# A transformer block's projection, its attention's operand tiles and its hand-over rounds: one cast on another engine, tiles filled in another block, stages in another order

## Chip, cores and metric

One core of one Trainium2 chip runs the whole program in one launch. The metric is the device time in microseconds (us), the median over executions.

## The reference, cut to what matters

Two layers, each an adaptive layer norm, a token mixer and a feed-forward part, over `x` of shape (4, 1024, 128). The change lies in the first layer. Its queries and keys are a linear map, a rotary turn and a gelu; each of the 16 heads has 8 channels; the attention is causal; behind it come the output map, a gate, a residual and the routing of 32 experts, of which each token takes 8.

```python
h = _layernorm(x, axis=-1) * (1 + ca) + sa
x = x + ga * _L0_attn_ref(h, ...)      # q, k = gelu(rope(h @ w + b)), softmax(q k / sqrt(8)) v @ wo + bo
h = _layernorm(x, axis=-1) * (1 + cb) + sb
x = x + gb * _L0_ffn_ref(h, ...)       # sigmoid(h @ Wr + br), top 8 of 32, experts
```

## The kernel before, in words

The 4096 tokens are worked in eight chunks of 512 columns (`CH`, `NCH`). The program is a row of blocks, and every engine finishes a block before any of them starts the next. Within a block each engine follows its own written order, and semaphores join them. Nothing is scheduled by a planner.

**`project`** (L348 to L492) makes queries and keys for a chunk c and stores them in DRAM (`qk_parts`), each float32 value as three bf16 pieces whose sum is the value.

- PE multiplies (L387, L392, L377).
- DVE adds the bias and multiplies by cosine and sine (L413 and L415, twice each, sources in PSUM), then adds the two halves (L419, `add`).
- ACT takes the gelu (L451) and casts it to the first piece (L458, `cut[0]`).
- POOL subtracts the piece from the value (L471, `left[0]`); DVE casts the rest to the second piece (L425, `cut[1]`).
- POOL subtracts again (L476, `left[1]`); ACT casts what is left to the third piece (L438, `cut[2]`).
- SP sends each piece to DRAM (L488), seven transfers a chunk.

In its round c, ACT does: `ckv` gelu of c (L446), gelu of c, third cast of c-2, first cast of c, copy of the values of c-1 (L461). DVE does the turn and add of c, then the second cast of c-1. POOL does the first subtraction of c, then the second of c-1. `rest` has two buffers.

**`attend`** (L501 to L882) loads from `qk_parts` into `q_rows` and `k_rows`, two buffers each. Rows that no load fills must hold 0 in `q_rows` and 1 in `k_rows`. DVE sets them at the block's start (L819, L820), and SP's first load waits for all four fills:

```python
sp.wait_ge(ones_set, 4)
for it in range(2):
    for part in range(2):
        load(it, it, part)
```

**`hand_over`** (L885 to L1145) is a pipeline over the chunks. Its helper `rounds` calls a list of (how many rounds behind, stage) for each engine:

```python
for i in range(NCH + 6):
    for behind, stage in stages:
        if 0 <= i - behind < NCH:
            stage(i - behind)
```

PE: `turn` (L941) transposes the attention's output, `map_out` (L949) is the output map, `turn_back` (L956) transposes it to tokens, `turn_x` (L966) transposes the normed rows, `logits` (L976) is the router, `turn_routes` (L986) transposes the routing weights. DVE: `add` (L1090) to the residual, `measure` (L1095) and `collect` (L1113) mean and variance, `move` (L1100, L1106) norms half of the rows, `bias` (L1118) and `choose` (L1124 to L1142) pick the experts. ACT: `copy` (L997), `gate` (L1007), `high` (L1020) norms the other half, `keep` (L1035) scales into `hT`, `affinity` (L1012) is the sigmoid, `keep_routes` (L1026, L1028) stores the weights. POOL: `deviation` (L1054, L1056) makes the inverse deviation from `collect`'s result, which `move` and `high` need, and `cut` (L1065 to L1071) splits the weights for `turn_routes`.

Of the kernel before, what the change touches and what calls it, by code (L numbers as in the profile page):

```python
# [17 lines left out]
BF = mybir.dt.bfloat16  # L18
# [19 lines left out]
G0 = 4  # L38
# [291 lines left out]
def first_layer(nc, dram, g):  # L330

    parts = nc.dram_tensor("qk_parts", [2, H0, 4, HD0, TOK], BF, kind="Internal").ap()
    with ExitStack() as ctx:
# [3 lines left out]
        project(nc, g, parts, v_tok)  # L337
        attend(nc, g, parts, v_tok, o_tok)
# [7 lines left out]
def project(nc, g, parts, v_tok):  # L346
# [3 lines left out]
    with ExitStack() as ctx:  # L350
# [7 lines left out]
        rest = pair("rest", [P, 2, CH])  # L358
# [8 lines left out]
        with nc.Block() as block:  # L367
# [30 lines left out]
            def _(dve):  # L398
                for side in range(2):
                    nc.vector.memset(ckv[side][32:33, :], 1.0).then_inc(ones_set, 1)  # L400
                dve.wait_ge(g["l0a_loaded"], 16)
                for c in range(NCH + 1):
                    if c < NCH:
                        part, out = c % (S // CH), straight[c % 2]
                        cos = w[:, L0A.at["cos"][0] + part * CH:L0A.at["cos"][0] + (part + 1) * CH]
                        sin = w[:, L0A.at["sin"][0] + part * CH:L0A.at["sin"][0] + (part + 1) * CH]
                        if c >= 2:
                            dve.wait_ge(gelu_ready, c - 1)
                        if c:
                            dve.wait_ge(rot_step, 5 * c)  # L410
                        for k, n in enumerate(("bqr", "bkr")):
                            dve.wait_ge(proj_ready, 2 * c + k + 1)
                            nc.vector.scalar_tensor_tensor(out[:, k, :], ps[:, 2 * k, :], L0A(w, n), cos,  # L413
                                                           ALU.add, ALU.mult).then_inc(rot_step, 1)
                            nc.vector.scalar_tensor_tensor(turned[:, k, :], ps[:, 2 * k + 1, :], L0A(w, n + "_rot"),  # L415
                                                           sin, ALU.add, ALU.mult).then_inc(rot_step, 1)
                            dve.wait_ge(rot_step, 5 * c + 2 * k + 2)
                            dve.sem_inc(pair_read, 1)
                        nc.vector.tensor_tensor(out[:, :, :], out[:, :, :], turned[:, :, :], ALU.add).then_inc(rot_step, 1)  # L419
                    if c:  # L420
                        side = (c - 1) % 2
                        dve.wait_ge(left[0], c)
                        if c >= 3:
                            dve.wait_ge(stored[side][1], (c - 1) // 2 * STORES[1])
# [2072 lines left out]
```

## Time and profile before

| | us |
|---|---|
| runs of the kernel | 2718.63, 2719.28, 2724.11 (median 2719.28) |
| the profiled execution, its own time | 2724.92 |
| its span | 2723.1 |
| busy in the span: PE, DVE, ACT, POOL | 2322.0, 1906.2, 1343.7, 1006.3 |
| projection's block, about | 31.4 to 103.75 |
| attention's block, about | 103.75 to 661.9 |
| hand-over's block, about | 661.9 to 746.3 |

The table is read from the top down: the profile is one execution, 1.8 us longer than its span and 5.6 us above the median. Busy time is a sum of instructions; where it stands in the span decides what it is worth. The blocks' bounds are where the engines' first instructions of each block stand in the timeline.

### The profile page before, as it was taken

To read this page: it belongs to the slowest core of one execution; us is meant where nothing else is said; L and a number is where in the kernel's file an instruction comes from. 1 tells how busy PE (TensorE), PEld (TensorE's weight loads), DVE (VectorE), ACT (ScalarE), POOL (GpSimd) and SP (SyncE) were. 2 spreads that over 40 slices of the span, in tenths; PEclk is the share of its full clock that TensorE was granted. 3 is DMA by queue.
4 is the path that set the end of the run, shared out by engine and by line. 5 is a ranking of instruction groups with operands and counts; after the bars stand their busy time and mean duration, and the time that the engine had idled before them with its cause. 6 is when DMAs were issued, how large, how long until landed. Compare 5 with 4: busy or idle time off the path is not lost. (4 is left out here: it accounts for less than half of the span.)

```text
span 2723.1 us, 45585 instructions
## 1 busy us (share of the span) xinstructions
PE 2322.0 (85%) x14170; PEld 1163.8 (43%) x14170; DVE 1906.2 (70%) x2979; ACT 1343.7 (49%) x2916; POOL 1006.3 (37%) x911
## 2 busy tenths in 40 slices
PE   7399999998699999985877777768999797999887
PEld 3144444443444344331232323224666543666643
DVE  6787777773444444477998888967888535888833
ACT  4266666666422222237555454545666423666632
POOL 4411111112400000036666666656666324666511
PEclk9699999999599999987999999988999898999989
DMA  4300000000000000000000000010111000111101
GB/s 156 91 16 28 24 26 28 24 25 1 12 0 0 0 0 0 0 1 0 0 0 1 0 0 0 0 66 20 29 31 31 21 0 12 30 29 29 29 5 31
DMA packets 45034, 54.23 MB, mean 20 GB/s; under 512 B 8400, under 2 KB 36048, under 8 KB 44496
## 3 DMA queue, kind: packets, MB, share of 16 engines
q1 hardware_dynamic: 44880, 52.26, 7.0%
q8 instruction: 86, 1.41, 0.2%
q14 instruction: 68, 0.56, 0.1%
HBM read 25.63 MB, written 9.44 MB: 13 GB/s over the span
## 5 line engine op out<-in xcount | busy, mean ns | idle before, releaser
L832 DVE TENSOR_REDUCE at_pm<-ps 128x1 f32<-128x512 f32 (+3 forms) x768 | 383.9, 551 | 106.0 <-PE ps L662 67.4
L798 ACT ACTIVATE at_p<-ps 128x512 f32<-128x512 f32 (+3 forms) x768 | 336.3, 489 | 178.9 <-PE ps L684 126.4
L1679 POOL TENSOR_TENSOR sc_seen<-hT 128x1024 f32<-128x1024 f32 x128 | 301.0, 2352 | 185.9 <-DVE hT L1735 156.9
L1735 DVE TENSOR_TENSOR_SCAN hT<-sc_decay,ps 128x1024 f32<-128x1024 f32 x128 | 292.6, 2286 | 18.9 <-ACT sc_decay L1643 12.3
L1580 PE MATMUL ps<-sc_seen,ident 128*128 128x512 f32 x512 | 263.5, 639 | 37.1 <-POOL sc_seen L1679 27.5
L662 PE MATMUL ps<-at_k,at_q 125*128 125x512 bf16 (+3 forms) x768 | 251.4, 330 | 42.4 <-DMA at_k<-qk_parts 33.9
L681 PE MATMUL ps<-at_q,at_k 128*128 128x512 bf16 (+3 forms) x768 | 247.1, 327 | 3.0 <-ACT at_p L798 2.4
L1279 ACT ACTIVATE mi_gate<-ps,w_odd 128x512 f32<-128x512 f32 (+1 forms) x136 | 93.6, 688 | 312.5 <-PE ps L1228 296.2
L1648 ACT ACTIVATE hT<-ps 128x1024 f32<-128x1024 f32 x128 | 131.1, 1024 | 219.9 <-POOL sc_seen L1679 129.8
L2056 ACT ACTIVATE la_p<-ps,la_nm 128x128 f32<-128x128 f32 x512 | 182.5, 382 | 113.5 <-DVE la_nm L2114 113.5
L1304 DVE SCALAR_TENSOR_TENSOR mi_up<-ps,w_odd,mi_gate 128x512 f32<-128x512 f32 x128 | 96.0, 750 | 173.1 <-ACT mi_gate L1279 173.1
L1570 PE MATMUL ps<-ss_bc,ss_sel 96*128 96x512 bf16 (+1 forms) x508 | 137.5, 393 | 75.9 <-DVE ps L1730 66.3
L1902 POOL TENSOR_TENSOR la_rn<-la_rn,la_pw 128x16 f32<-128x16 f32 x64 | 187.6, 2931 | 5.3
L1730 DVE TENSOR_TENSOR ps<-sc_drive,ps 128x1024 f32<-128x1024 f32 x128 | 157.3, 1229 | 25.6 <-PE ps L1570 16.2
L628 POOL CAST at_mp<-at_mr 16x128 bf16<-16x128 f32 x32 | 9.1, 284 | 440.1 <-ACT at_mr L783 440.1
L697 PE MATMUL ps<-at_p,at_v 128*32 128x512 f32 (+3 forms) x1536 | 163.4, 498 | 7.0 <-ACT at_oT L776 5.4
L1580 PEld LDWEIGHTS ps<-sc_seen,ident 128*128 128x128 f32 x512 | 92.2, 197 | 157.4 <-POOL sc_seen L1679 88.8
L1962 PE MATMUL ps<-w_odd,la_hs 128*128 128x512 f32 x256 | 136.9, 660 | 26.1 <-DVE la_t L2142 16.7
L1643 ACT ACTIVATE sc_decay<-w_odd,ss_a 128x1024 f32<-128x1024 f32 (+1 forms) x128 | 146.6, 1146 | 19.1 <-DVE hT L1735 16.1
L238 POOL MEMSET n2power<- 128x32 f32 x1 | 0.1, 126 | 417.0 <-POOLq L1218 417.0
L1894 POOL TENSOR_TENSOR la_t<-la_t 128x1024 f32<-128x1024 f32 x64 | 150.7, 2355 | 0.0
L1240 PE MATMUL ps<-mi_prod,w_odd 128*128 128x512 f32 x256 | 132.4, 598 | 4.7 <-DVE mi_prod L1308 4.7
(297 smaller groups left out, 4897.2 us busy)
## 6 DMA issues: line engine op xcount, KB each, us to landing
la_vs<-la_v SPq DMA_DIRECT2D x128, 128.0 KB, 2.3
qk_parts<-pj_piece SPq DMA_DIRECT2D x56, 128.0 KB, 2.4
w_odd<-in_w_l1f SPq DMA_DIRECT2D x1, 4361.0 KB, 13.9
at_k<-qk_parts SPq DMA_DIRECT2D x32, 128.0 KB
w_odd<-in_w_l0f SPq DMA_DIRECT2D x1, 3313.5 KB, 16.1
at_q<-qk_parts SPq DMA_DIRECT2D x32, 96.0 KB
resid<-in_x SPq DMA_DIRECT2D x4, 512.0 KB, 7.1
at_q<-qk_parts SPq DMA_DIRECT2D x32, 64.0 KB
```

The costliest lines, as they stand in the source:

```text
L662: last = nc.tensor.matmul(ps[:, bank, 0:n], q_rows[side][0:FULL, c, h, (qt % TPC) * P:(qt % TPC + 1) * P], k_rows[side][0:FULL, h, k0:k0 + ...
L681: last = nc.tensor.matmul(ps[:, bank, 0:n], k_rows[side][:, h, kt * P:(kt + 1) * P], q_rows[side][:, c, h, q0 - c * CH:CH], start=True, st ...
L697: last = nc.tensor.matmul(ps[32 * h:32 * h + 32, BANK_PV, lo:CH], values[side][:, kt, h, :], probs[pv_of(c, kt) % 3][:, h, lo:CH], start=( ...
L798: nc.scalar.activation(probs[pv_of(c, kt) % 3][:, h, lo:CH], ps[:, BANK_S2 + u % RING, 0:CH - lo], ACT.Exp, scale=HD0 ** -0.5).then_inc(p_ ...
L832: nc.vector.tensor_reduce(part_max[side][:, c, h * TPC + qt % TPC, k0 // CH:k0 // CH + 1], ps[:, BANK_S1 + u % SCORES, 0:n], axis=AX.X, op ...
L1580: last = nc.tensor.matmul(ps[:, BANK_Y + c, :], g["ident"][:, :], seen[n % 2][:, c * CH:(c + 1) * CH], start=(n == 0), stop=(n == NS - 1))
L1679: nc.gpsimd.tensor_tensor(seen[n % 2][:, :], state[n % 2], c_rows[n % 2], ALU.mult).then_inc(weighed, 1)
L1730: nc.vector.tensor_tensor(flat(BANK_PUSH), drive[half][:, :], flat(BANK_B), ALU.mult).then_inc(pushed, 1)
L1735: nc.vector.tensor_tensor_scan(state[n % 2], decay[n % 2][:, :], flat(BANK_PUSH), 0.0, ALU.mult, ALU.add).then_inc(scanned, 1)
L1894: nc.gpsimd.tensor_tensor(straight[:, :], straight[:, :], turned[:, :], ALU.add).then_inc(joined, 1)
L1902: nc.gpsimd.tensor_tensor(rnorm[:, :], rnorm[:, :], power[:, :], ALU.pow).then_inc(rn_step, 1)
L2056: nc.scalar.activation(probs[n % 2][:, r, p, :], ps[:, BANK_S + r, p * KEYS:(p + 1) * KEYS], ACT.Exp, bias=neg_max[n % 2][:, r, p:p + 1], ...
```

## The change

Three edits.

1. In `project`, the second cast moves from DVE (L425, `tensor_copy`) to ACT (a new helper `middle_part`, an activation with Copy). ACT's round c becomes: `ckv` gelu of c, gelu of c, second cast of c-1, first cast of c, third cast of c-2, copy of the values of c-1. `rest` has three buffers, and POOL's first subtraction of c waits, from c = 3, until the third cast of c-3 is made.
2. `q_rows` and `k_rows` are allocated around both blocks. They are filled in `project`: `k_rows[0]` by DVE ahead of its chunks, the other three by POOL ahead of its chunks. SP's first load in `attend` waits for `rows_set` in place of `ones_set`, on the same count of 4.
3. In `hand_over`, the lists of `rounds` are in another order for PE, ACT and DVE. Every stage keeps its distance in rounds.

```diff
@@ first_layer
-        project(nc, g, parts, v_tok)
-        attend(nc, g, parts, v_tok, o_tok)
+        with ExitStack() as inner:
+            q_rows = [inner.enter_context(nc.sbuf_tensor(f"at_q{i}", [P, 2, G0, CH], BF)) for i in range(2)]
+            k_rows = [inner.enter_context(nc.sbuf_tensor(f"at_k{i}", [P, G0, S], BF)) for i in range(2)]
+            rows_set = take_semaphore(nc, g, "at_rows_set")
+            project(nc, g, parts, v_tok, q_rows, k_rows, rows_set)
+            attend(nc, g, parts, v_tok, o_tok, q_rows, k_rows, rows_set)
@@ project
-        rest = pair("rest", [P, 2, CH])
+        rest = [sb(f"rest{i}", [P, 2, CH]) for i in range(3)]
@@ project, vector
+                nc.vector.memset(k_rows[0][:, :, :], 1.0).then_inc(rows_set, 1)
                 dve.wait_ge(g["l0a_loaded"], 16)
...
-                        dve.wait_ge(left[0], c)
-                        if c >= 3:
-                            dve.wait_ge(stored[side][1], (c - 1) // 2 * STORES[1])
-                        nc.vector.tensor_copy(piece[side][1][:, :, :], rest[side][:, :, :]).then_inc(cut[1], 1)
@@ project, scalar
+                def middle_part(c):
+                    side = c % 2
+                    act.wait_ge(left[0], c + 1)
+                    if c >= 2:
+                        act.wait_ge(stored[side][1], c // 2 * STORES[1])
+                    nc.scalar.activation(piece[side][1][:, :, :], rest[c % 3][:, :, :], ACT.Copy).then_inc(cut[1], 1)
...
-                    if c >= 2:
-                        last_part(c - 2)
+                    if 0 < c <= NCH:
+                        middle_part(c - 1)
                     if c < NCH:
                         act.wait_ge(gelu_ready, c + 1)
                         if c >= 2:
                             act.wait_ge(stored[side][0], c // 2 * STORES[0])
                         nc.scalar.activation(piece[side][0][:, :, :], act_out[side][:, :, :], ACT.Copy).then_inc(cut[0], 1)
+                    if c >= 2:
+                        last_part(c - 2)
@@ project, gpsimd
+                for side in range(2):
+                    nc.gpsimd.memset(q_rows[side][:, :, :, :], 0.0).then_inc(rows_set, 1)
+                nc.gpsimd.memset(k_rows[1][:, :, :], 1.0).then_inc(rows_set, 1)
                 for c in range(NCH + 1):
                     if c < NCH:
                         side = c % 2
 
                         pool.wait_ge(cut[0], c + 1)
-                        nc.gpsimd.tensor_tensor(rest[side][:, :, :], act_out[side][:, :, :], piece[side][0][:, :, :],
+                        if c >= 3:
+                            pool.wait_ge(cut[2], c - 2)
+                        nc.gpsimd.tensor_tensor(rest[c % 3][:, :, :], act_out[side][:, :, :], piece[side][0][:, :, :],
                                                 ALU.subtract).then_inc(left[0], 1)
@@ attend
-                sp.wait_ge(ones_set, 4)
+                sp.wait_ge(rows_set, 4)
...
-                for side in range(2):
-
-                    nc.vector.memset(q_rows[side][:, :, :, :], 0.0).then_inc(ones_set, 1)
-                    nc.vector.memset(k_rows[side][:, :, :], 1.0).then_inc(ones_set, 1)
@@ hand_over, tensor
-                rounds(((0, turn), (1, map_out), (2, turn_back), (3, turn_x), (4, logits), (6, turn_routes)))
+                rounds(((2, turn_back), (3, turn_x), (4, logits), (0, turn), (1, map_out), (6, turn_routes)))
@@ hand_over, scalar
-                rounds(((0, copy), (1, gate), (5, affinity), (3, high), (6, keep_routes), (3, keep)))
+                rounds(((3, high), (5, affinity), (3, keep), (0, copy), (1, gate), (6, keep_routes)))
@@ hand_over, vector
-                rounds(((2, add), (2, measure), (3, move), (2, collect), (4, bias), (5, choose)))
+                rounds(((3, move), (2, add), (2, measure), (4, bias), (2, collect), (5, choose)))
```

Where the instructions stand, in three places. In the projection, one of ACT's middle rounds, from one `ckv` gelu to the copy of the values, before:

```order
L446 ACTIVATE pj_ckv<-ps,w_even 32x512
L451 ACTIVATE pj_act<-pj_straight 128x1024
L438 ACTIVATE pj_piece<-pj_rest 128x1024
L458 ACTIVATE pj_piece<-pj_act 128x1024
L461 ACTIVATE ca_v<-ps 128x512
```

and now:

```order
L455 ACTIVATE pj_ckv<-ps,w_even 32x512
L460 ACTIVATE pj_act<-pj_straight 128x1024
L443 ACTIVATE pj_piece<-pj_rest 128x1024
L467 ACTIVATE pj_piece<-pj_act 128x1024
L436 ACTIVATE pj_piece<-pj_rest 128x1024
L447 ACTIVATE ca_v<-ps 128x512
```

The third cast (L438, now L436) moved behind the first one, and the second cast (L443) stands where it was.

In the hand-over, a full round of PE (the names are those of the stages' operands: `ca_o` is read by `turn`, `ho_oT` by `map_out`, `ho_z` by `turn_back`, `ho_xh` by `turn_x`, `hT` by `logits`, `ho_spread` by `turn_routes`), before:

```order
L941 MATMUL ps<-ident,ca_o 128x128 x4
L949 MATMUL ps<-ho_oT,w_even 128x512
L956 MATMUL ps<-ident,ho_z 128x128 x4
L966 MATMUL ps<-ident,ho_xh 128x128 x4
L976 MATMUL ps<-w_odd,hT 128x32 x4
L986 MATMUL ps<-ident,ho_spread 128x128 x4
```

and now:

```order
L964 MATMUL ps<-ident,ho_z 128x128 x4
L974 MATMUL ps<-ident,ho_xh 128x128 x4
L984 MATMUL ps<-w_odd,hT 128x32 x4
L949 MATMUL ps<-ident,ca_o 128x128 x4
L957 MATMUL ps<-ho_oT,w_even 128x512
L994 MATMUL ps<-ident,ho_spread 128x128 x4
```

`turn_back` opens the round in place of `turn`, so `turn` and `map_out` now stand between `logits` of one chunk and `turn_back` of another.

The same round on DVE, without `choose`, before:

```order
L1090 TENSOR_TENSOR resid<-resid,ps 128x512
L1095 BN_STATS ho_stats<-resid 128x6 x4
L1100 SCALAR_TENSOR_TENSOR ho_offset<-ho_mv,ho_rstd 128x4
L1106 TENSOR_SCALAR ho_xh<-resid,ho_mv,ho_rstd 128x128 x2
L1113 BN_AGGR ho_mv<-ho_stats 128x2 x4
L1118 TENSOR_TENSOR ho_left<-ps,w_odd 128x128
```

and now:

```order
L1108 SCALAR_TENSOR_TENSOR ho_offset<-ho_mv,ho_rstd 128x4
L1114 TENSOR_SCALAR ho_xh<-resid,ho_mv,ho_rstd 128x128 x2
L1098 TENSOR_TENSOR resid<-resid,ps 128x512
L1103 BN_STATS ho_stats<-resid 128x6 x4
L1126 TENSOR_TENSOR ho_left<-ps,w_odd 128x128
L1121 BN_AGGR ho_mv<-ho_stats 128x2 x4
```

`move` now comes ahead of `add` and `measure`, and `bias` ahead of `collect`.

## Rows read from the trace of the kernel before

**Rows 1.** Windows: length; busy us of PE, PEld, DVE, ACT, POOL; clock; DMA share; GB/s.

```profile
31.00:104.00 73.00, 51.17 (x144) 22.77 (x144) 55.31 (x50) 35.06 (x43) 39.88 (x18) 0.84 0.37 101
...
200.00:660.00 460.00, 447.56 (x3725) 204.03 (x3717) 334.26 (x721) 311.37 (x741) 50.50 (x148) 1.00 0.08 23
...
662.00:746.00 84.00, 53.12 (x208) 38.81 (x208) 40.57 (x241) 36.27 (x65) 39.60 (x85) 0.60 0.03 10
```

**Rows 2.** Timeline of the projection, 58 to 66 us: start, us, engine, line.

```profile
58.85 2.61 DVE L425 CAST pj_piece<-pj_rest 128x1024 bf16<-128x1024 f32 x1
...
58.96 1.06 ACT L451 ACTIVATE pj_act<-pj_straight 128x1024 f32<-128x1024 f32 x1 [2.28 <-DVE pj_straight L419]
...
60.95 1.06 ACT L438 ACTIVATE pj_piece<-pj_rest 128x1024 bf16<-128x1024 f32 x1 [0.93 <-POOL pj_rest L476]
...
61.38 0.74 DVE L413 SCALAR_TENSOR_TENSOR pj_straight<-ps,w_even 128x512 f32<-128x512 f32 x1
...
61.91 1.04 ACT L458 ACTIVATE pj_piece<-pj_act 128x1024 bf16<-128x1024 f32 x1
...
63.02 2.13 POOL L471 TENSOR_TENSOR pj_rest<-pj_act,pj_piece 128x1024 f32<-128x1024 f32 x1 [2.11 <-ACT pj_piece L458]
...
64.48 1.75 DVE L419 TENSOR_TENSOR pj_straight<-pj_straight,pj_turned 128x1024 f32<-128x1024 f32 x1
...
65.11 3.11 POOL L476 TENSOR_TENSOR pj_rest<-pj_rest,pj_piece 128x1024 f32<-128x1024 f32 x1
```

**Rows 3.** Timeline of the projection's first rounds.

```profile
37.89 0.75 DVE L413 SCALAR_TENSOR_TENSOR pj_straight<-ps,w_even 128x512 f32<-128x512 f32 x1 [1.19 <-PE ps L387]
...
39.44 1.23 DVE L419 TENSOR_TENSOR pj_straight<-pj_straight,pj_turned 128x1024 f32<-128x1024 f32 x1
...
42.92 2.13 POOL L471 TENSOR_TENSOR pj_rest<-pj_act,pj_piece 128x1024 f32<-128x1024 f32 x1 [15.80 <-ACT pj_piece L458]
...
44.05 2.09 DVE L419 TENSOR_TENSOR pj_straight<-pj_straight,pj_turned 128x1024 f32<-128x1024 f32 x1
```

**Rows 4.** Timeline of the projection's end, gelu of chunk 7 onwards.

```profile
88.20 1.06 ACT L451 ACTIVATE pj_act<-pj_straight 128x1024 f32<-128x1024 f32 x1 [2.27 <-DVE pj_straight L419]
...
97.08 2.12 POOL L476 TENSOR_TENSOR pj_rest<-pj_rest,pj_piece 128x1024 f32<-128x1024 f32 x1 [0.63 <-DVE pj_piece L425]
...
99.23 1.06 ACT L438 ACTIVATE pj_piece<-pj_rest 128x1024 bf16<-128x1024 f32 x1 [1.20 <-POOL pj_rest L476]
```

**Rows 5.** View of the tile pj_piece: ns min/median/max, first and last start.

```profile
L488 SPq DMA_DIRECT2D qk_parts<-pj_piece x56: 538/600/683, 42.9 to 100.9; - x56
```

**Rows 6.** Timeline of the attention's start.

```profile
103.75 0.35 POOL L602 MEMSET at_mask<- 128x128 f32 x2 [4.54 <-POOLq L367]
...
113.23 3.47 DVE L820 MEMSET at_k<- 128x4096 bf16 x1 [0.80 <-issue]
...
116.73 1.45 SPq L568 DMA_DIRECT2D at_q<-qk_parts  x3
...
121.92 0.27 PE L662 MATMUL ps<-at_k,at_q 125*128 125x128 bf16 x1 [33.86 <-DMA at_k<-qk_parts]
```

**Rows 7.** Timeline of the hand-over's start, POOL and DVE.

```profile
662.04 1.80 POOL L1043 MEMSET ex_sel<- 96x2048 bf16 x1
...
662.11 1.76 DVE L1085 TENSOR_SCALAR ho_bo<-mod,w_even 128x4 f32<-128x4 f32 x1 [0.40 <-PEq L557]
```

**Rows 8.** Timeline of the hand-over, PE.

```profile
673.57 0.84 PE L966 MATMUL ps<-ident,ho_xh 128*128 128x128 f32 x4 [2.27 <-DVE ho_xh L1106]
...
674.68 1.02 PE L949 MATMUL ps<-ho_oT,w_even 128*128 128x512 f32 x2
...
698.96 1.91 PE L949 MATMUL ps<-ho_oT,w_even 128*128 128x512 f32 x2
...
725.38 1.51 PE L966 MATMUL ps<-ident,ho_xh 128*128 128x128 f32 x4 [2.25 <-DVE ho_xh L1106]
```

**Rows 9.** View of waits, 662 to 746 us: total, times, longest.

```profile
PE ps L966 <- DVE ho_xh L1106: 19.1, 8, 3.0
```

More of the change, by code:

```diff
@@ L343, in first_layer, with project @@
         mix(nc, g, weights_T, exact_T, select)
-def project(nc, g, parts, v_tok):
+def project(nc, g, parts, v_tok, q_rows, k_rows, rows_set):
     with ExitStack() as ctx:
@@ new lines, in _ @@
+                for c in range(NCH):
+                    part, out = c % (S // CH), straight[c % 2]
+                    cos = w[:, L0A.at["cos"][0] + part * CH:L0A.at["cos"][0] + (part + 1) * CH]
+                    sin = w[:, L0A.at["sin"][0] + part * CH:L0A.at["sin"][0] + (part + 1) * CH]
+                    if c >= 2:
+                        dve.wait_ge(gelu_ready, c - 1)
+                    if c:
+                        dve.wait_ge(rot_step, 5 * c)
+                    for k, n in enumerate(("bqr", "bkr")):
+                        dve.wait_ge(proj_ready, 2 * c + k + 1)
+                        nc.vector.scalar_tensor_tensor(out[:, k, :], ps[:, 2 * k, :], L0A(w, n), cos,
+                                                       ALU.add, ALU.mult).then_inc(rot_step, 1)
+                        nc.vector.scalar_tensor_tensor(turned[:, k, :], ps[:, 2 * k + 1, :], L0A(w, n + "_rot"),
+                                                       sin, ALU.add, ALU.mult).then_inc(rot_step, 1)
+                        dve.wait_ge(rot_step, 5 * c + 2 * k + 2)
+                        dve.sem_inc(pair_read, 1)
+                    nc.vector.tensor_tensor(out[:, :, :], out[:, :, :], turned[:, :, :], ALU.add).then_inc(rot_step, 1)
@@ L437, in last_part, with keep_values @@
                         act.wait_ge(stored[side][2], c // 2 * STORES[2])
-                    nc.scalar.activation(piece[side][2][:, :, :], rest[side][:, :, :], ACT.Copy).then_inc(cut[2], 1)
+                    nc.scalar.activation(piece[side][2][:, :, :], rest[c % 3][:, :, :], ACT.Copy).then_inc(cut[2], 1)
+                def middle_part(c):
[4 more added lines that the diff above has]
+                    nc.scalar.activation(piece[side][1][:, :, :], rest[c % 3][:, :, :], ACT.Copy).then_inc(cut[1], 1)
+                def keep_values(c):
+                    act.wait_ge(v_ready, c + 1)
+                    nc.scalar.activation(v_tok[:, c * CH:(c + 1) * CH], ps[:, 5 + c % 2, :], ACT.Copy).then_inc(v_copied, 1)
                 for c in range(NCH + 2):
```

32 lines of the change are left out of this document (5 added, 27 removed).

## Prediction, before the result was known

> **What bounds the kernel now.** I read the windows first, to see what the three touched stages are worth, then the timeline of each, then the waits. The windows [rows 1] give the projection 73 us in which no engine is full (PE 51, DVE 55, ACT 35, POOL 40), the attention 460 us with PE busy for 448 of them, and the hand-over 84 us with PE 53, DVE 41, ACT 36, POOL 40. The first and last are chains of waits, and the attention's inside is bound by PE. So the inside of the attention is not touched, and what counts is how early it starts and how long its neighbours are.
>
> The projection repeats every 7.31 us: gelus (L451) stand at 58.96 and, four chunks later, at 88.20 [rows 2, 4]. The reader is to see a pattern of blocking between DVE and POOL [rows 2]. POOL's first subtraction runs 63.02 to 65.15. DVE's add starts at 64.48 and ends at 66.23, 1.08 us behind the end of the subtraction, though alone it takes 1.23 us [rows 3]. POOL's second subtraction, 2.12 us when nothing disturbs it [rows 4], takes 3.11 beside that add, and the cast, which needs 0.6 us or so behind POOL's 60.91, is drawn as 2.61. One waits for the other to end. The add is the engine's handle on the period: add ends, gelu 0.04 later, third cast only once the second subtraction is done (60.95), first cast (61.91), first subtraction 1.11 later (63.02), 2.13 us of it, and the next add ends 1.08 later: 4.10 + 2.13 + 1.08 = 7.31.
>
> **Projection, the cast.** ACT's third cast, which waits for the second subtraction, no longer stands between gelu and first cast; the second cast does, and what it needs was ready before the add. The first subtraction then starts 0.04 + 0.96 + 0.96 + 1.11 = 3.07 us behind the add (0.96 is the step between two of ACT's casts, 60.95 to 61.91), and the period is 3.07 + 2.13 + 1.08 = 6.28, 1.03 less. DVE can't undercut this: its four multiplications and the start of the next add take 3.10 us (61.38 to 64.48), plus about 0.1 for the add's own end, so the add is asked for at 3.2, just behind POOL. Chunk 1's add ends at 46.14 as before [rows 3]; six periods of 6.28 put chunk 7's at 83.82, where it was at 88.16: 4.3 us. The tail: from gelu of 7 to the end of the last cast was 99.23 + 1.06 - 88.20 = 12.09 [rows 4]. Now 3.03 to the first subtraction, three subtractions of 2.1, a cast of 1.06: 10.4, so 1.7 less. Together 6.0. ACT's round grows by 1.06 to 35.06 / 8 + 1.06 = 5.4 of 6.28 [rows 1], SP issues seven transfers of 0.60 [rows 5], 4.2 of 6.28: neither binds. The new wait on the third cast of c-3 is met a round earlier.
>
> **Projection, the fills.** DVE's fill takes 3.47 [rows 6]. It stands before the first multiplication, and what it delays is taken back, since the second pair waited 1.19 for PE [rows 3]: nothing. POOL was idle for 15.8 us before 42.92 [rows 3]. Its three fills have 4096 elements each, twice those of a fill of 1.80 us [rows 7], so 3 x 3.5 = 10.5 us from about 31.4, the block's start, done at about 41.9: covered, with 1 us to spare. If they took over 3.8 us each, the first subtraction would slip by the rest.
>
> But a fill may block DVE as a subtraction does. No row shows a DVE add beside a POOL fill. The nearest one is the hand-over's first instruction on DVE: 4 elements a partition, 1.76 us, ending at 663.87 where POOL's fill ends at 663.84 [rows 7]. By it, the add of chunk 0, asked for at 39.44, ends at 41.9 + 1.08 = 43.0 and not at 40.7, and all behind it shifts by 2.3. The other end is zero, since that row's instruction is of another kind. I take the nearest row, 2.3. **The projection gives 6.0 - 2.3 = 3.7.**
>
> A rule of the Trainium skill speaks against this choice: "SBUF — State Buffer", section "Who interferes with whom", says that a DVE instruction with two SBUF inputs contends with a GpSimd instruction that reads SBUF and not with one that only writes it. By it the term is 6.0.
>
> **Attention's start.** The block began at 103.75. The last of DVE's four fills ended at 116.70, SP's first load went out at 116.73, and PE's first product came at 121.92, after 33.9 us of idling for that load [rows 6]. With the fills made, SP's wait is met at the block's start, so the load goes out at about 103.8: **12.9 us**. Nothing else is late in its place: PE's idle time ended on that transfer, and from load to first product it is 5.2. The bounds are 12 (if SP starts late in the block) and 13.1.
>
> **Hand-over.** The transposes of the normed rows (`turn_x`) stand at 673.57 for chunk 0 and 725.38 for chunk 7 [rows 8]: 51.8 us for seven steps, 7.4 each. PE waits for DVE before every one of them, 19.1 us in all [rows 9]: in one round it did `turn_back`, DVE then `add`, `measure`, `move`, and only then came `turn_x`. The new order asks for `move` of a chunk whose mean and deviation are from the round before, so `turn_x` follows `turn_back` at once, and `add` and `measure` run beside PE's `turn_x` and `logits`. What is then the bound? PE without that wait is 51.8 - 19.1 = 32.7 us for the seven steps, at the mixed clock of 0.60 [rows 1]. DVE is 40.57 less that blocked 1.76, by 8: 4.85 a chunk, 34.0 for seven. ACT is 4.5 and POOL, with its preparation, 4.95 a chunk. DVE and PE are so near each other that one waits for the other now and then: `add` for `turn_back`, `bias` for `logits`, and `high`, which now stands behind `keep_routes` (two copies of 0.6). I give that 0.7 a step, 4.9 in all. The steps take 38.9 and **the hand-over gives 12.9**. Ends: 17.8 if DVE alone bounds, 5.3 if PE's 53.12 / 8 = 6.64 a chunk does, seven times 46.5. The head and the drain are taken to stay as they are.
>
> TensorE's clock is the reason for that wide end. The output map shows both levels, 1.02 us at 2.4 GHz and 1.91 at 1.2 [rows 8], with waits of 2.3 to 3 us before the drops. Shorter waits should hold the higher level for more of the stage.
>
> **Sum.** 3.7 + 12.9 + 12.9 = 29.5. The profiled execution (2724.92, span 2723.1) would go to 2695.4; it stands 5.6 above the median of 2719.28. Against the median: 2719.28 - 29.5 = 2689.8.
>
> **Rivals.**
>
> - *The fills don't block the add.* By that mechanism the projection keeps its 2.3: 2687.5. For it: the one row against is of another kind of instruction. Against: every other pair of DVE and POOL in these rows blocks.
> - *DVE wins the race, or alone bounds the hand-over.* The add is asked for only 0.1 us behind POOL's subtraction. Where it comes first it ends at 3.2 + 1.23 = 4.4 and not 6.28, until PE's own step becomes the bound (51.17 / 8 = 6.4 busy, overlaps counted twice [rows 1]); I allow it 3 us in all. With 17.8 from the hand-over and no blocking fill: 2719.3 - 9.0 - 12.9 - 17.8 = 2679.6.
> - *The wait moves.* `turn_back` opens the round and needs `gate`, which follows `map_out`: in rounds without `turn_routes` between them PE stands for the 0.8 us of `gate`. If the clock stays at 1.2 GHz as well, PE's 46.5 us hold: 5.3 in place of 12.9, 2697.4.
> - *Slower.* The attention's 460 us are PE's, at a clock of 1.00 [rows 1]. Work at 1.2 GHz takes up to twice as long. If the new start left PE at that level for over 30 us of such work, nearly one of the 16 iterations, the whole gain is gone, and at 45 us the kernel is 2735. Nothing in the rows speaks for it: 12 us of idling in 460 are as before.
> - *It does nothing*: some other load or mask was due at 121.9 anyway and ACT's queue takes back the cast: the hand-over alone, 2706.4, or no change.
>
> **How the numbers follow.** Chances: the forecast 0.42, fills that don't block 0.28, the faster case 0.10, the moved wait 0.15, does little 0.04 (half of it within 0.2%), slower 0.01. Range: the low end is the faster case with 1.5 for the runs' scatter, 2678; the high end takes the moved wait and the low bounds of the rest (2 + 12 + 5.3 = 19.3), 2700. About 0.2%, 5.4 us, is what a measurement of this kernel can tell from no change. Faster 0.97, same 0.02, slower 0.01.
>
> **What would show it.** In the changed kernel's profile: gelus of the projection 6.3 us apart; the first add 1.2 us long if fills don't block, over 3 if they do; SP's first load within 0.2 of the attention's first instruction and the first product 5.2 behind it; `turn_x` every 5.5 us, with almost no wait for DVE before it. Wrong would be: gelus 7.3 apart, a first product over 6 us into the block, `turn_x` every 6.6 or more, or an inside of the attention that is longer than 541 us from first product to hand-over.

## The result, and the profile after

| | before | changed |
|---|---|---|
| median of four runs each, us | 2721.29 (2718.63 to 2724.11) | 2694.78 (2686.33 to 2700.40) |
| ratio, 95% interval | | 0.9898 (0.9878 to 0.9918) |
| the profiled execution, us | 2724.92 | 2700.40 |
| its span, us | 2723.1 | 2698.6 |

The change takes 26.5 us off the median and 24.5 off the span of the profiled execution. The forecast was 29.5 and 2689.8. A span is the sum of five stretches that follow one another, and the two traces are compared by them. Each bound is the start of one instruction: the first of the attention's block (a fill on POOL; in the changed kernel SP's first load starts with it), PE's first product, POOL's first fill of the hand-over, and ACT's table load behind it.

| us | before | changed | gain |
|---|---|---|---|
| to the attention block's first instruction | 103.75 | 98.21 | 5.54 |
| from there to the first product | 18.17 | 5.05 | 13.12 |
| first product to hand-over | 540.07 | 541.62 | -1.55 |
| hand-over, to the table load | 84.32 | 74.27 | 10.05 |
| the rest | 1976.79 | 1979.45 | -2.66 |

Windows of the changed kernel, for the same three stages as in [rows 1] (length; busy us of PE, PEld, DVE, ACT, POOL; clock; DMA share; GB/s):

```profile
31.00:98.00 67.00, 49.32 (x144) 22.13 (x144) 48.66 (x43) 41.75 (x50) 50.03 (x19) 0.88 0.40 110
181.50:641.50 460.00, 448.09 (x3719) 204.42 (x3718) 335.86 (x724) 312.05 (x742) 50.68 (x148) 1.00 0.09 23
645.00:719.00 74.00, 49.18 (x208) 35.29 (x208) 40.34 (x241) 35.73 (x65) 39.62 (x85) 0.64 0.04 11
```

Over the 460 us in the middle of the attention the engines do what they did, at a clock of 1.00. In the hand-over every engine but PE has nearly the same busy time as before (within 0.6 us) in 10 us less, and the clock went only from 0.60 to 0.64. PE's busy time fell by 3.9.

The 1.55 us that the inside of the attention took longer arose in its first 37 us: ACT's first copy of an output (`at_oT`) stands 35.45 us behind the first product in the kernel before and 37.10 in the changed one, and from there the two keep their distance to within 0.2. Windows 22 us behind the first product, changed, then before:

```profile
125.30:129.30 4.00, 3.79 (x18) 2.04 (x18) 3.10 (x8) 1.79 (x3) 0.00 (x0) 0.57 0.00 0
...
143.90:147.90 4.00, 3.84 (x32) 2.31 (x33) 3.97 (x11) 3.04 (x7) 0.07 (x1) 1.00 0.00 0
```

TensorE was at 1.2 GHz for some 3 us of those 4, and did 18 matmuls in place of 32.

Timeline of the changed projection, one period of the middle, ACT, DVE and POOL, to be laid beside [rows 2]:

```profile
59.27 1.06 ACT L460 ACTIVATE pj_act<-pj_straight 128x1024 f32<-128x1024 f32 x1 [1.33 <-DVE pj_straight L423]
...
61.18 1.04 ACT L467 ACTIVATE pj_piece<-pj_act 128x1024 bf16<-128x1024 f32 x1
...
62.30 2.13 POOL L485 TENSOR_TENSOR pj_rest<-pj_act,pj_piece 128x1024 f32<-128x1024 f32 x1 [1.07 <-ACT pj_piece L467]
62.45 3.06 DVE L423 TENSOR_TENSOR pj_straight<-pj_straight,pj_turned 128x1024 f32<-128x1024 f32 x1
...
64.38 3.12 POOL L490 TENSOR_TENSOR pj_rest<-pj_rest,pj_piece 128x1024 f32<-128x1024 f32 x1
65.54 1.06 ACT L460 ACTIVATE pj_act<-pj_straight 128x1024 f32<-128x1024 f32 x1 [1.32 <-DVE pj_straight L423]
```

The gelus are 6.27 us apart. The first subtraction starts 3.03 behind the gelu, and the add, asked for 0.15 behind it, is held until 65.51, 1.08 behind the subtraction's end. The pattern is the forecast one, and DVE loses the race by 0.15 us in every round.

Timeline of its first rounds, for [rows 3]:

```profile
33.63 3.47 DVE L405 MEMSET at_k<- 128x4096 bf16 x1 [0.92 <-issue]
...
37.02 0.63 DVE L417 SCALAR_TENSOR_TENSOR pj_straight<-ps,w_even 128x512 f32<-128x512 f32 x1
...
38.42 3.51 POOL L477 MEMSET at_k<- 128x4096 bf16 x1
...
40.01 1.23 DVE L423 TENSOR_TENSOR pj_straight<-pj_straight,pj_turned 128x1024 f32<-128x1024 f32 x1
```

The add of chunk 0 lies inside POOL's third fill and takes its 1.23 us: the fill doesn't block it. But DVE's own fill holds the first multiplication until 37.02.

Timeline of the attention's start, for [rows 6]:

```profile
98.21 1.45 SPq L580 DMA_DIRECT2D at_q<-qk_parts  x3
...
103.26 0.26 PE L674 MATMUL ps<-at_k,at_q 125*128 125x128 bf16 x1 [18.11 <-DMA at_k<-qk_parts]
```

The load goes out with the block's first instruction, and the first product is 5.05 behind it.

Timeline of PE in the hand-over, for [rows 8]:

```profile
655.76 1.11 PE L974 MATMUL ps<-ident,ho_xh 128*128 128x128 f32 x4 [2.91 <-DVE ho_xh L1114]
...
667.30 1.12 PE L964 MATMUL ps<-ident,ho_z 128*128 128x128 f32 x4 [0.87 <-ACT ho_z L1015]
668.21 1.06 PE L974 MATMUL ps<-ident,ho_xh 128*128 128x128 f32 x4
...
675.21 1.06 PE L974 MATMUL ps<-ident,ho_xh 128*128 128x128 f32 x4
...
682.15 0.38 PE L974 MATMUL ps<-ident,ho_xh 128*128 128x128 f32 x2
683.36 0.44 PE L974 MATMUL ps<-ident,ho_xh 128*128 128x128 f32 x2 [0.82 <-ACT ho_xh L1028]
...
698.42 1.49 PE L974 MATMUL ps<-ident,ho_xh 128*128 128x128 f32 x4 [1.27 <-DVE ho_xh L1114]
```

And its waits between 640 and 745 us (total, times, longest), for [rows 9]:

```profile
PE ps L994 <- POOL ho_spread L1075: 10.4, 4, 3.9
PE ps L974 <- DVE ho_xh L1114: 5.7, 4, 2.9
PE ps L964 <- ACT ho_z L1015: 5.1, 7, 0.9
```

Seven steps of `turn_x` take 42.66 us, where they took 51.81. The wait for DVE fell from 19.1 to 5.7. In its place `turn_back`, which opens the round, waits 0.87 for `gate`. Between 661 and 682 the steps are 7.0 us long at a clock of 0.50, and then 5.1 to 5.9, most of that time at 1.00 (from 682.1 to 695.7).

### The profile page after: what moved, and what is told of

It is laid out like the page before. It is cut to its first block and busy times, and to the rows that moved or that the text cites. A ratio compares the mean times of both kernels' runs of the same rounds, so it can differ in the third digit from the quotient of the medians.

```text
span 2698.6 us, 45590 instructions
## 1 busy us (share of the span) xinstructions
PE 2321.9 (86%) x14170; PEld 1162.6 (43%) x14170; DVE 1889.7 (70%) x2968; ACT 1350.1 (50%) x2924; POOL 1017.4 (38%) x914
```

## The experiments

The first four take the change apart and try the wait for `gate`. `e1_cast` is the kernel before with the second cast on ACT and three buffers of `rest`, and nothing else of the change.

> The kernel before with the second cast on ACT and three rest buffers; fills and hand-over as before. Theory 1 (each of the three parts is worth what its own block shows): gelus of the projection 6.3 us apart in place of 7.31, the first add at 39.4 and 1.2 us long as before, the attention's first instruction 6.0 us earlier (97.8 in place of 103.75), the time 6 us less than before. Rival (ACT's queue takes the cast back, and the shorter projection of the changed kernel is owed to POOL's and DVE's fills having shifted their race): gelus stay near 7.3, the block ends within 1.5 us of 103.75.

Measured: 2712.31 us, ratio 0.9962 (0.9947 to 0.9977). From the second one on, gelus are 6.26 and 6.27 apart, the last at 83.00, and the attention's block starts at 96.84, 6.91 us earlier than before. The first add stands at 38.66 and not 39.44, though nothing ahead of it was edited: PE's second pair came 0.8 us earlier (and 0.5 in `e3_order`), which is scatter of the projection's start. Without it the cast is worth 6.1. **Theory 1 holds** for the projection. The median fell by 10.9 us and not by 6: in the profiled execution the hand-over, with its old order, and the unchanged code behind it were shorter too (table below).

`e2_fills` is the kernel before with the four fills in the projection alone.

> The kernel before with the tiles filled during the projection; cast and hand-over as before. Theory 1: the first multiplication comes at about 37.0, not 35.3, the first add about 0.6 us late (40.0) and 1.2 us long, the projection 0.5 us longer, the attention's first product 5.1 to 5.2 us behind its first instruction, so some 12.5 us earlier in all, and the time 12 to 12.5 us less. Rival (a fill of POOL's blocks DVE's add as a subtraction does): the first add ends at 43.0, the projection is 2.3 us longer or more, and the time is 10.5 us less. Second rival (the attention's inside gives back what an earlier start brings, by a lower clock): from first product to hand-over more than 541.6 in place of 540.1.

Measured: 2708.90 us, ratio 0.9947 (0.9926 to 0.9968). First multiplication 37.01, first add 40.00 and 1.23 long. The block's end is 0.94 later than before (104.69), the first product at 110.31, 11.61 earlier; 5.62 passed between load and product. The inside took 541.77. The rival of the blocking fill falls. The one on the inside has its number, and the clock was at 1.2 GHz for some 3 us at the same place as in the changed kernel; whether that is its reason is taken up below the table of all stretches.

`e3_order` is the kernel before with the three lists of `rounds` in their new order.

> The kernel before with the new order in the hand-over alone. Theory 1: the hand-over's block takes 74.3 in place of 84.3 us, steps of turn_x of 7.0 us at a clock of 0.5 and then 5.1 to 5.9 at a higher one, the attention's inside stays at 540.1, the time 10 us less. Rival (what of the gain is lost, about 4 us of 28.6 in the blocks' sums, is lost behind the hand-over because of its new end): the rest of the program from the table load on takes 1979 in place of 1976.8, and the time is 7.5 us less.

Measured: 2712.95 us, ratio 0.9954 (0.9939 to 0.9969). The block took 70.96 and not 74.3, and the rest 1977.5, so the rival's 1979 wasn't reached. PE's windows by 12 us in this kernel:

```profile
662.00:674.00 12.00, 5.82 (x29) 3.62 (x30) 5.42 (x17) 4.11 (x7) 9.58 (x7) 0.87 0.00 0
674.00:686.00 12.00, 10.26 (x36) 7.12 (x35) 4.61 (x24) 6.58 (x11) 2.54 (x4) 0.50 0.00 1
686.00:698.00 12.00, 9.93 (x53) 6.99 (x51) 9.99 (x63) 8.05 (x16) 6.38 (x16) 0.78 0.00 1
698.00:710.00 12.00, 8.72 (x57) 6.03 (x55) 10.57 (x71) 8.68 (x16) 9.06 (x25) 1.00 0.20 65
```

The same order of the same instructions, but one step of 7.0 and one of 6.6 in place of three of 7.0, as the clock was back at 1.00 from about 691, 18 us behind the first `turn_x`, where the changed kernel needed 26. The seven steps took 39.70, 0.8 from the forecast's 38.9. So the term for the order isn't one number: it hangs on how long PE stays at 1.2 GHz.

`e4_turn_x_first` is the changed kernel with

```diff
-                rounds(((2, turn_back), (3, turn_x), (4, logits), (0, turn), (1, map_out), (6, turn_routes)))
+                rounds(((3, turn_x), (2, turn_back), (4, logits), (0, turn), (1, map_out), (6, turn_routes)))
```

> The changed kernel, with turn_x ahead of turn_back in PE's rounds, so that the wait for gate (0.87 us in each of the slow steps) lies beside turn_x. Theory 1 (in the slow steps PE at 1.2 GHz and its wait for gate add up): steps of 7.0 become 6.1 to 6.3, the hand-over's block is 3 to 4 us shorter (71 in place of 74.3), and PE waits for ACT's ho_z under 1 us in all. Rival A (PE is not what sets the step; DVE's chain move, add, measure is): steps stay at 6.8 to 7.0, and PE waits for DVE instead. Rival B (the clock, not the wait, decides): steps 6.1 or below at once with the clock over 0.9 from the start, the block at 66 to 68.

Measured: 2699.69 us, ratio 0.9916 (0.9893 to 0.9939); the block took 80.56, 6.3 longer. Its waits of PE in the hand-over:

```profile
PE ps L974 <- DVE ho_xh L1114: 13.7, 7, 5.4
...
PE ps L974 <- ACT ho_xh L1028: 4.5, 4, 1.5
...
PE ps L964 <- ACT ho_z L1015: 0.9, 1, 0.9
```

**Theory 1 falls.** The wait for `gate` is down to one of 0.9, but the one for DVE rose by 8.0 and the one for ACT by 3.5: `turn_x` now asks before `move` and `high` are done. The seven steps took 49.40. The order of the change is the better one, because `turn_back` is the work that covers `move`.

The next four look at single causes. `e9_keep_busy` keeps PE at work in the head of the hand-over:

```diff
                 def turn_x(c):
+                    if c == 0:
+                        for j in range(18):
+                            nc.tensor.transpose(ps[:, BANK_L, (j % TPC) * P:(j % TPC + 1) * P], ident[:, :], ident[:, :])
                     pe.wait_ge(low_ready, c + 1)
```

> The changed kernel, and PE does 18 more transposes of the identity into a bank that is not yet in use, ahead of the first turn_x, where it stood for 2.91 us; their result is overwritten. Theory 1 (the idle time before the first turn_x is why TensorE's clock falls to 1.2 GHz for the next 27 us, and at 1.2 GHz PE's round and its wait for gate make the 7.0 us steps): the granted clock stays at 1.00 past the first turn_x, the steps are 5.2 to 5.6 from the start, seven of them 37 to 39 in place of 42.7, the hand-over's block 69 to 71 in place of 74.3. Rival (the waits of 0.87 us for gate in every round make it fall anyway, a round later): at most one step is shorter, the block 73 to 75.

Measured: 2693.70 us, ratio 0.9894 (0.9872 to 0.9916); windows of its hand-over:

```profile
645.00:657.00 12.00, 8.08 (x52) 5.50 (x50) 5.61 (x19) 4.80 (x9) 9.15 (x6) 1.00 0.00 0
657.00:669.00 12.00, 8.97 (x46) 5.43 (x44) 7.05 (x45) 8.56 (x15) 3.67 (x6) 0.86 0.01 2
669.00:681.00 12.00, 10.71 (x51) 7.81 (x52) 8.91 (x57) 6.89 (x15) 7.32 (x21) 0.72 0.00 0
```

The clock was 1.00 until 661, 5.6 us past the first `turn_x`, then 0.50 for 3 to 7 us at a time up to 692. Steps were 4.2 to 6.7, seven of them 38.70, the block 69.88. The block and the level at the first `turn_x` are as theory 1 has them; the even steps of 5.2 to 5.6 are not. The first `turn_x` came 10.87 behind the block's start, where it came 10.88 behind it, so that of the 4.4 us none is the wait: 4.0 lie in the steps behind it and 0.4 in the drain. **That the idle time before the first `turn_x` costs 4.4 us isn't shown**: `e3_order` and `e6_psum_add` have the same order without the transposes and took 70.9, so 3.4 of the 4.4 lie within what this order does by itself. The median shows nothing of it; the table of all stretches below says why.

`e10_select_later` moves POOL's affine selects out of the head:

```diff
-                for k in range(3):
-                    v = select[...]
-                    nc.gpsimd.affine_select(...).then_inc(sel_step, 1)
-                pool.wait_ge(sel_step, 3)
+                def select_rows(k):
+                    if k >= 3:
+                        return
+                    v = select[...]
+                    nc.gpsimd.affine_select(...).then_inc(sel_step, 1)
+                    pool.wait_ge(sel_step, k + 1)
...
-                rounds(((2, deviation), (5, cut)))
+                rounds(((2, deviation), (2, select_rows), (5, cut)))
```

> The changed kernel, with POOL's three affine selects (6.59 us together) made one by one behind the first three deviations in place of ahead of them. Theory 1 (they hold the first deviation until 653.64 though DVE's collect was done at 652.1): the first turn_x comes 1.5 us earlier, 9.4 us behind the block's start in place of 10.9, PE's wait before it is 1.4 and not 2.9, and the block is at least 1.5 us shorter; with the clock at 2.4 GHz for longer, 3 to 5 us shorter. Rival (a select of POOL's beside DVE's add or measure holds DVE back, or POOL is then late for the second deviation): the first turn_x is early, but the second step is over 6.5 us and the block 74 as before.

Measured: 2694.47 us, ratio 0.9889 (0.9864 to 0.9914); the block took 77.99, 3.7 longer, and the first `turn_x` came 11.6 behind the block's start, later than the 10.9 of the changed kernel. Timeline of its DVE and POOL:

```profile
653.08 1.04 POOL L1067 TENSOR_TENSOR ho_rstd<-ho_rstd,ho_power 128x4 f32<-128x4 f32 x1
654.16 0.16 DVE L1111 SCALAR_TENSOR_TENSOR ho_offset<-ho_mv,ho_rstd 128x4 f32<-128x4 f32 x1 [1.58 <-POOL ho_rstd L1067]
654.24 2.53 DVE L1117 TENSOR_SCALAR ho_xh<-resid,ho_mv,ho_rstd 128x128 f32<-128x128 f32 x2
654.28 2.15 POOL L1059 TENSOR_SCALAR_AFFINE_SELECT ex_sel<-ex_sel 32x2048 bf16<-32x2048 bf16 x1 [0.16 <-POOL ho_rstd L1067]
```

The deviation was indeed 1.2 us early, but DVE's `move`, 0.60 us alone, took 2.53 beside the select, in each of three rounds. **The rival holds**: DVE was blocked, and not in the instructions that I had named. Only 1.9 of the 3.7 us lie there, up to the end of the third step. The last four steps took 25.5 and not 23.2, at a clock that fell and rose several times where the changed kernel's stood at 1.00 for 14 us; why it did isn't shown.

`e6_psum_add` takes the second SBUF source from DVE's adds:

```diff
-                        nc.vector.scalar_tensor_tensor(turned[:, k, :], ps[:, 2 * k + 1, :], ...
+                        nc.vector.scalar_tensor_tensor(ps[:, 7, :], ps[:, 2 * k + 1, :], ...
...
-                    nc.vector.tensor_tensor(out[:, :, :], out[:, :, :], turned[:, :, :], ALU.add).then_inc(rot_step, 1)
+                        nc.vector.tensor_tensor(out[:, k, :], out[:, k, :], ps[:, 7, :], ALU.add).then_inc(rot_step, 1)
```

> The changed kernel, with the turned half of the projection written to a bank of PSUM and added from there in two adds of 128x512, so that no DVE instruction of the chunk loop has two sources in SBUF. Theory 1 (POOL's subtraction blocks an add with two SBUF sources, and this sets the period of 6.27): adds take 0.7 to 0.8 us also beside a subtraction, POOL's second subtraction takes 2.13 and not 3.1, and the gelus come every 5.5 to 5.8 us, the pace of the first chunks of the kernel before and of ACT's round of 5.4; the projection's block is 3 to 4 us shorter, the time 3 to 4 us less. Rival A (any DVE instruction waits while POOL works on SBUF): the period stays at 6.2 or more. Rival B (PE sets the step all the same): adds are short, gelus 6.0 to 6.3 apart.

Measured: 2685.62 us, ratio 0.9864 (0.9837 to 0.9890). Timeline of its projection:

```profile
61.94 0.69 DVE L422 TENSOR_TENSOR pj_straight<-pj_straight,ps 128x512 f32<-128x512 f32 x1 [0.15 <-DVE ps L418]
62.09 2.12 POOL L491 TENSOR_TENSOR pj_rest<-pj_rest,pj_piece 128x1024 f32<-128x1024 f32 x1
62.66 1.06 ACT L461 ACTIVATE pj_act<-pj_straight 128x1024 f32<-128x1024 f32 x1 [0.75 <-DVE pj_straight L422]
...
68.35 1.06 ACT L461 ACTIVATE pj_act<-pj_straight 128x1024 f32<-128x1024 f32 x1 [0.75 <-DVE pj_straight L422]
```

An add takes 0.69 beside a subtraction, the second subtraction 2.12 and not 3.12, and the gelus are 5.69 apart. The block ends at 93.59, 4.62 earlier than in the changed kernel, more than the 3 to 4 expected. **Theory 1 holds.**

`e5_fill_reads` asks whether reading is what blocks:

```diff
-                nc.gpsimd.memset(k_rows[1][:, :, :], 1.0).then_inc(rows_set, 1)
+                pool.wait_ge(rows_set, 3)
+                nc.gpsimd.tensor_copy(k_rows[1][:, :, :], k_rows[0][:, :, :]).then_inc(rows_set, 1)
```

> The changed kernel, with POOL's third fill (of ones) made by a copy from the tile that DVE has filled with ones: the same values, but an instruction that reads SBUF. Theory 1 (a POOL instruction that only writes leaves DVE's add alone, one that reads SBUF blocks it): the first add, 1.23 us at 40.01 beside a fill in the changed kernel, now lasts until the copy has ended, over 2 us. Rival (a fill that happened to be in a gap; or copies too leave it alone, since only POOL instructions with two sources block): 1.2 to 1.3 us again, though it lies inside the copy.

One execution, 2704.3 us. Timeline:

```profile
38.51 3.60 POOL L478 COPY at_k<-at_k 128x4096 bf16<-128x4096 bf16 x1
...
39.98 3.21 DVE L423 TENSOR_TENSOR pj_straight<-pj_straight,pj_turned 128x1024 f32<-128x1024 f32 x1
```

The copy is as long as the fill (3.60 and 3.51), but the add now takes 3.21 and ends at 43.19, 1.08 behind the copy's end: the very step that the prediction had for the fill. The block's end slipped by 1.96. **Theory 1 holds.**

The last four: the changed kernel once more, an edit of the drain, and the edits together. `after_again` is the changed kernel.

> The changed kernel itself once more. Theory 1 (what the changed kernel's profiled execution lacks against the sum of its blocks is scatter of unchanged code: from the table load behind the hand-over to the end, ten executions have taken 1970.9 to 1981.5): blocks up to the hand-over as before within 1 us (projection's end 98.2, first product 103.3, hand-over 74.2, or about 71 if TensorE's clock rises a step earlier), the rest anywhere from 1971 to 1982, and the median 26 to 29 us under that of the kernel before. Rival (the change costs 2.7 us behind the hand-over): the rest is 1979 or more again.

Measured: 2687.65 us (2683.21 to 2696.82), ratio 0.9869 (0.9852 to 0.9886). Load at 98.08, first product 104.27, inside 541.54, hand-over 74.29, the rest 1974.90. **Theory 1 holds** for the stretches, with the first product 1.0 later. The median lies 33.7 us under that of the kernel before and not 26 to 29. Each of the two ratios (0.9898 and 0.9869) lies outside the other's interval, and the intervals overlap by 0.0008: for this kernel the interval of four runs says less than it seems to.

`e7_drain` is the changed kernel with

```diff
-                rounds(((3, high), (5, affinity), (3, keep), (0, copy), (1, gate), (6, keep_routes)))
+                rounds(((3, high), (3, keep), (0, copy), (1, gate), (4, affinity), (6, keep_routes)))
```

> The changed kernel, with ACT's rounds in the order high, keep, copy, gate, affinity, keep_routes, affinity four rounds behind in place of five. Theory 1 (in the drain affinity of the last chunk stands behind two copies of routes that come late, and choose with it; POOL's last cut then follows the one before at once): the last turn_x to the table load takes 18.3 to 18.9 in place of 20.7 us, the time 2 us less than the changed kernel's. Rival (POOL's chain of cuts, 3.1 us each, bounds the drain and not affinity; or affinity, now a round earlier, holds keep or copy back in the full rounds): the drain stays at 20.5 or more, or the steps get longer by what the drain wins.

Measured: 2690.17 us, ratio 0.9883 (0.9867 to 0.9898). From the last `turn_x` to the table load 18.64 and not 20.73, as theory 1 has it; but the seven steps took 46.16 and not 42.66, as the rival's second half has it. The block took 75.68. PE waits for `high` within four of the steps, up to 1.19 us. A gain of 2.1 in the drain went with a loss of 3.5 in the steps. That ACT's order causes all of it isn't shown. A third step of 8.1 with a wait of 0.85 for `high` speaks for it, but the last four (6.6, 6.8, 6.3, 5.9) ran at a clock that fell and rose several times; steps of this length stand in `e8_both` and `e10_select_later` with the other order, and `e11_more` below has this order and seven steps of 41.60.

`e8_both` has the edits of `e6_psum_add` and `e9_keep_busy`.

> The changed kernel with the two edits that shortened their blocks, the adds from PSUM in the projection and PE's 18 transposes ahead of the first turn_x. Theory 1 (blocks follow one another, so what each wins adds up): attention's first load at 93.6, hand-over's block 69.9 us, together 4.6 + 4.4 = 9 us less than the changed kernel, a median of about 2685 and a ratio of about 0.986 to the kernel before. Rival (an earlier start of the hand-over changes the level of TensorE's clock there, and the transposes no longer hold it): the block takes 71 to 75, and the ratio is that of the adds alone, 0.9864, or worse.

Measured: 2682.99 us (2677.74 to 2688.23), ratio 0.9856 (0.9839 to 0.9874), the lowest of all. The load goes out at 93.71, as expected; the hand-over took 72.00, not 69.9: steps of 4.8, 4.6, 6.0, 6.6, 6.7, 6.3 and 5.9. Against the changed kernel that is 2.3 less and not 4.4, and against `e6_psum_add`, which had no transposes, 1.15 more. **The rival holds in the hand-over**: its length follows the level of the clock, and the transposes at one place don't fix that level for the stage. The two medians, 2682.99 and 2685.62, don't tell the kernels apart.

`e11_more` is that kernel with DVE's fill behind its chunks and the order of `e7_drain` on ACT.

> The kernel of both edits, and besides DVE's fill of ones behind its eight chunks in place of ahead of them, and ACT's other order of the hand-over (affinity four rounds behind, ahead of keep_routes). Theory 1: without the fill ahead of it the first multiplication comes at about 35.3 in place of 36.9, the projection is 1 to 1.5 us shorter, since a fill only writes and leaves POOL's last subtractions alone; the drain is 2 us shorter: 3 us less than the kernel of both edits. Rival (the late fill takes 3.47 us from POOL's last subtractions, as a cast or a two-source add of DVE does): the subtractions beside it take over 3 us, and the projection is up to 2 us longer than with both edits.

Measured: 2688.31 us, ratio 0.9872 (0.9855 to 0.9888). The first multiplication came at 35.62, and the load still went out at 93.78. Timeline of its projection's end:

```profile
79.92 1.06 ACT L461 ACTIVATE pj_act<-pj_straight 128x1024 f32<-128x1024 f32 x1 [1.11 <-DVE pj_straight L421]
80.69 3.47 DVE L424 MEMSET at_k<- 128x4096 bf16 x1 [0.80 <-issue]
...
82.94 2.12 POOL L486 TENSOR_TENSOR pj_rest<-pj_act,pj_piece 128x1024 f32<-128x1024 f32 x1 [1.82 <-ACT pj_piece L468]
```

Both theories fall in the projection: DVE's fill, under which a subtraction starts and takes its 2.12, blocks nothing, and the 1.25 us that the first gelu gained (40.20 against 41.45) were gone by the last one (79.92 against 79.84). Most of the lead was gone by the third gelu (51.10 against 51.37), after DVE had waited 0.63 for PE at 40.80. In the hand-over the drain was 18.58 again, so that the drain's part of theory 1 holds; the block took 71.06, 0.9 less than in `e8_both`. The median is 5.3 above that of `e8_both`, with 3.6 us more behind the hand-over.

**All stretches, side by side.** The three behind the first product, of each profiled execution:

| us | first product to hand-over | hand-over | the rest |
|---|---|---|---|
| before | 540.07 | 84.32 | 1976.79 |
| e1_cast (old order) | 540.54 | 82.44 | 1971.14 |
| e2_fills (old order) | 541.77 | 85.34 | 1970.88 |
| e3_order | 540.20 | 70.96 | 1977.53 |
| changed | 541.62 | 74.27 | 1979.45 |
| after_again | 541.54 | 74.29 | 1974.90 |
| e5_fill_reads | 541.58 | 74.27 | 1981.49 |
| e6_psum_add | 540.49 | 70.85 | 1974.10 |
| e4_turn_x_first | 540.21 | 80.56 | 1971.06 |
| e7_drain | 540.56 | 75.68 | 1974.07 |
| e8_both | 540.27 | 72.00 | 1973.35 |
| e9_keep_busy | 541.38 | 69.88 | 1972.65 |
| e10_select_later | 540.51 | 77.99 | 1972.57 |
| e11_more | 540.21 | 71.06 | 1976.92 |

The first and last column are the same code in all fourteen. The inside of the attention takes 540.1 to 540.6 or 541.4 to 541.8. The second group (`e2_fills`, the changed kernel twice, `e5_fill_reads`, `e9_keep_busy`) is the five executions in which the clock fell to 1.2 GHz 22 us behind the first product, for some 3 us; in the other nine it didn't fall so late. All five have the fills in the projection, as six of the other nine have, so an early start can bring this drop of the clock and doesn't always. The means of the two groups are 1.2 us apart; no run forced the drop. The rest takes 1970.9 to 1981.5, a spread of 10.6 us. With ACT's instructions of the fourteen laid beside each other, most of the spread arises in three places: within the scan, from its first decay to the third norm (spread 6.7), between the first local attention and its feed-forward (3.0), and at the end of the second local attention, up to its feed-forward (6.6; the changed kernel's profiled execution has 2.25 there over the one before). Most other stretches agree within 0.3. TensorE's time at 1.2 GHz in the rest goes from 188 to 213 us, and the three executions with the most (`e3_order` 206, the changed kernel 208, `e5_fill_reads` 213) are the three longest. Whether the clock is the cause or goes with it was not tried.

## Why the prediction was right

Time and sign were right; the steps were so in part. That the blocks' sum of 28.7 came so near the forecast's 29.5 is partly luck: the projection gave 1.8 more than forecast and the hand-over 2.9 less, for reasons that have nothing to do with each other. Two of the prediction's own signs of being wrong were met as well: the inside of the attention took more than 541 us, and three steps of `turn_x` were over 6.6.

- *The cast, 6.0*: right. The period is 6.27 against 6.28, from the last gelu to the end of the last cast 10.40 against 10.4. `e1_cast` alone gives 6.1 beyond the scatter of the start.
- *The fills of POOL block the first add, -2.3*: wrong. The add took 1.23 beside a fill. The step that failed is the choice of the nearest row: the row of 1.76 us [rows 7] is a TENSOR_SCALAR, and the add a TENSOR_TENSOR. `e10_select_later` shows a TENSOR_SCALAR blocked by a select on POOL, `e5_fill_reads` that the add is blocked by an instruction of the same length that reads. The rule of the Trainium skill that the prediction set against its choice was right. The same section of the Trainium skill, "Who interferes with whom" of "SBUF — State Buffer", also says that tensor_scalar, cast and copy, where their operands meet the conditions of the two-port modes, can take the ports that DVE shares with GpSimd, and it names no exception for a GpSimd instruction that only writes. The 1.76 us beside a fill and the 2.53 beside a select fit that; no run tried a TENSOR_SCALAR beside a fill and without it.
- *DVE's fill costs nothing*: wrong by 0.57 in the profiled execution (first add 40.01 against 39.44), and by up to 1.35 against `e1_cast`, where PE came early. The wait of 1.19 that was to take the delay back varies from run to run (0.37, 0.65, 1.19) and isn't a cushion to count on. The projection gave 5.54 and not 3.7: two errors of opposite sign.
- *Attention's start, 12.9*: right, 13.1. From load to product it is 5.0 to 6.7 in the fourteen executions, so the forecast's 5.2 was at the lower end.
- *Hand-over, 12.9*: the mechanism was right, the size only in part. The same order gave 10.0 in three profiled executions and 13.4 in two (84.32 less 74.3 and 70.9). The steps took 42.66 and 39.70 against 38.9. The mis-sized term is the allowance of 0.7 a step for PE and DVE waiting for each other: in a step at 1.2 GHz PE and its wait for `gate` need 7.0, which was the rival's "the wait moves", and there were one to three such steps. The head and the drain, taken to stay, gave 0.7 and 0.2 of the 10.0. "Shorter waits should hold the higher level for more of the stage" came true as 0.60 to 0.64 here and 0.71 in `e3_order`. What decides between the two isn't shown: with the wait of 2.9 us before the first `turn_x` filled, the block took 69.9, 72.0 and 71.1 (the last with ACT's other order), and without that 74.3 or 70.9.
- *Nothing elsewhere*: -1.6 and -2.7 in the two untouched stretches. The second is inside the spread of the table; the first is, too, but all five executions that have it have the early start, so it may be a cost of the change. Without them the sum of the blocks is 28.7 against 29.5 forecast. The two measurements, 26.5 and 33.7 us under their kernel before, lie on either side.
- *Slower by TensorE's clock in the attention*: not by what that rival asked for, over 30 us of work at 1.2 GHz. Between 181.5 and 641.5 the clock was 1.00, as before. But some 3 us at 1.2 GHz soon after the start go with the 1.5 us that the inside took longer.

## What to carry to other kernels

Where two engines can block each other, list the pairs of instructions that will lie beside each other by kind and by sources, before taking the price of a "nearest row": here the kind decided between 0 and 2 us a time, and moving one operand to PSUM was worth 4.6 us. In a pipeline of short stages put the work that needs nothing new between producer and consumer; a wait that is removed from the round's start may only move (`e4_turn_x_first`). Lay the untouched stretches of several executions side by side before a missing 3 us is explained: here they scatter by 10.6, as much as the new order of the hand-over is worth.

## What the runs showed of the hardware

- A POOL instruction that only wrote (a fill of 3.51 us) left DVE's two-source add alone at 1.23 us; a copy of 3.60 in its place made it 3.21. The blocked add ends 1.08 us behind POOL's end, behind a subtraction as behind a copy.
- A DVE TENSOR_SCALAR of 128x128, two in 0.60 us, took 2.53 beside an affine select on only 32 partitions.
- DVE's fill took 3.47 us beside POOL's first two, which took 6.96 together; POOL's third, with no DVE fill beside it, took 3.51; and a subtraction on POOL under DVE's fill took its 2.12.
- PE ran at 1.2 GHz from within a wait of 2.9 us on for 27 us, though it was busy for 10.3 and 11.1 of two times 12 us of them (from 657 to 681), and for 20.5 us in `e3_order`, with the same instructions in the same order there. With 2.13 us of transposes in that wait the level held at the first `turn_x` and fell 0.7, 0.8 and 5.6 us behind its start, in three executions.
- Some 3 us at 1.2 GHz, 22 us behind the attention's first product, go with 1.2 us more on average for its 540 us, in five of fourteen executions.
